# A gated delta-rule layer with an expert layer: filter matrix loaded whole, first inverse on another engine, preparation reordered

## What was changed

The Toeplitz matrix is laid out by numpy ahead of the launch and loaded by one DMA; the memset of its room and the two writes to DRAM are gone. 18 matmuls of ones are put in front of PE's first work. GpSimd writes its mask constants between the two halves of the layer norm's power, and computes the norms' power for k and for q in two instructions. VectorE takes q's transpose ahead of the second half's normalisation, puts off the short filter of pairs 2 and 3, and computes the first pair's inverse. 20 instead of 16 of the 32 long-filter channels stand ahead of the loop; the q and k projection of pair 1 moves from there into the first turn. The matrix of zeros for t_d is stored after the first scores have been sent off. Lines of context are cut.

```diff
@@ -31,7 +31,9 @@
-PADS_READY, ALL_CONSTS = 7, 33
+ONES_READY, PADS_READY, ALL_CONSTS = 1, 7, 33
+WARM = 18
+FIR_FIRST = 20
@@ -75,11 +77,7 @@
-rest = [("fir", channel) for channel in range(DH // 2, DH)]
-for what, count in (("t16", 2), ("t32", 2), ("w", 2)):
-    at = START.index((what, 0)) + 1
-    START[at:at] = rest[:count]
-    del rest[:count]
+rest = [("fir", channel) for channel in range(FIR_FIRST, DH)]
 for items in SCAN[:-1]:
@@ -270,19 +267,9 @@
-            sp.wait_ge(s["zeros_ready"], 1)
-            sp.dma_start(shear_d.rearrange("s (g c) k -> (s g) (c k)", g=4), toep_room[:, :]).then_inc(s["shear_stored"], 16)
-            sp.wait_ge(s["shear_stored"], 16)
-            sheared = bass.AP(shear_d.tensor, 0, [[D * LAGS * C + 1, C], [LAGS * C, D], [1, KL]])
-            sp.dma_start(sheared, flr.partition_broadcast(C)).then_inc(s["shear_stored"], 16)
-            sp.wait_ge(s["zeros_ready"], 2)
-            sp.dma_start(t_d.rearrange("m p j -> p m j"), t16[:, :, :]).then_inc(s["t_zeroed"], 16)
-            sp.wait_ge(s["shear_stored"], 32)
-            for h in range(H):
-                sp.dma_start(toep[C * h:C * h + C, :, :], shear_d[:, C * h:C * h + C, :]).then_inc(s["toep_loaded"], 16)
+            sp.dma_start(toep_room[:, :], toep_in).then_inc(s["toep_loaded"], 16)
             sp.wait_ge(s["ln_ms"], 2)
             sp.dma_start(w2_sb[:], w2.rearrange("e (c p) d -> p (e c) d", p=P)).then_inc(s["expert_loaded"], 16)
-            sp.wait_ge(s["t_zeroed"], 16)
@@ -293,6 +280,11 @@
                                  blocks[k, :, :, HB * k:HB * k + HB]).then_inc(s["a_items"], 16)
+
+                if u == 0:
+                    sp.wait_ge(s["zeros_ready"], 1)
+                    sp.dma_start(t_d.rearrange("m p j -> p m j"), t16[:, :, :]).then_inc(s["t_zeroed"], 16)
+                    sp.wait_ge(s["t_zeroed"], 16)
@@ -323,7 +315,6 @@
             link(pool.memset(ones[:], 1.0))
-            pool.memset(toep_room[:], 0.0).then_inc(s["zeros_ready"], 1)
             link(pool.memset(mh[:], -0.5))
@@ -332,11 +323,12 @@
-            for g in range(2):
+            def ln_power(g):
                 pool.wait_ge(s["ln_ms"], g + 1)
...
+            ln_power(0)
             for z, v in ((neg_low, -1.0), (keep_up, 1.0), (off_up, 1.0), (before, 1.0), (after, 1.0), (id16, 1.0),
@@ -357,15 +349,16 @@
             pool.memset(stats[:], 0.0).then_inc(s["consts_ready"], 1)
+            ln_power(1)
...
                 pool.wait_ge(s["ms_ready"], u + 1)
-                pool.tensor_tensor(rn[:, :, :], ss[:, :, :], mh[:, 0:2 * M].rearrange("p (a m) -> p a m", a=2),
-                                   ALU.pow).then_inc(s["rn_ready"], 1)
+                for a in (1, 0):
+                    pool.tensor_tensor(rn[:, a, :], ss[:, a, :], mh[:, 0:M], ALU.pow).then_inc(s["rn_ready"], 1)
             def first(u):
-                chain = chained(pool, "a1_pool", u, A1_POOL)
+                chain = chained(pool, "a1_pool", u - 1, A1_POOL)
@@ -376,6 +369,8 @@
+                if u == 0:
+                    return
                 pool.wait_ge(s["a_items"], u * 32 + 32)
@@ -453,6 +448,9 @@
+            pe.wait_ge(s["pool_consts"], ONES_READY)
+            for _ in range(WARM):
+                pe.matmul(ps[7][:, 0:P], ones[:], ones[:], start=True, stop=True)
             pe.wait_ge(s["pool_consts"], PADS_READY)
@@ -531,10 +529,9 @@
             pe.wait_ge(s["v_ready"], NPAIR)
-            pe.wait_ge(s["toep_loaded"], 64)
-            for c in range(16):
+            pe.wait_ge(s["toep_loaded"], 16)
+            for c in range(FIR_FIRST):
                 long_filter(c)
-            project(1)
             pe.wait_ge(s["long_ready"], 2)
@@ -634,7 +631,7 @@
                 def project_qk(part):
-                    if b is not None and u is not None:
+                    if u is not None:
                         conv(u, part)
@@ -817,9 +814,8 @@
-            for c in range(2):
+            for c in range(FIR_FIRST // 8):
                 long_out(c)
-            project(1)
@@ -877,7 +873,7 @@
-                    return lambda _: step(u) if b is not None and u is not None else None
+                    return lambda _: step(u) if u is not None else None
@@ -987,9 +983,9 @@
+            normal(0)
             dve.wait_ge(s["early_loaded"], 32)
             dve.wait_ge(s["late_loaded"], 16)
-            normal(0)
             scaled(wkc, wk_sb, 1)
@@ -999,11 +995,15 @@
-                v, f = vf[i % 2], sf[i % 2]
+                v = vf[i % 2]
                 dve.wait_ge(s["v_silu"], i + 1)
...
                 ins.then_inc(s["v_ready"], 1)
+
+            def short_v(i):
+
+                v, f = vf[i % 2], sf[i % 2]
                 dve.wait_ge(s["short_first"], i + 1)
@@ -1025,11 +1025,6 @@
-            def to_hc(u, chain):
-                k_hc(u)
-                q_hc(u)
-                norms(u, chain)
-
             def to_beta(u, chain):
@@ -1037,11 +1032,12 @@
             def normalise(u, chain):
-                dve.wait_ge(s["rn_ready"], u + 1)
+                dve.wait_ge(s["rn_ready"], u * 2 + 1)
                 freed(dve, "moved", u)
...
                 dve.transpose(flat(kq_t[:, 0, :, :]), flat(kn_next[:, :, :]))
+                dve.wait_ge(s["rn_ready"], u * 2 + 2)
                 chain(dve.tensor_tensor(qk_hc[:, 0, :, :], qk_hc[:, 0, :, :],
@@ -1073,22 +1069,44 @@
+            def inverse():
+
+                chain = chained(dve, "a1_dve", 0, A1_POOL)
+                dve.wait_ge(s["a_items"], 32)
+                chain(dve.tensor_tensor(t_it[:, :, :], a_it[:, :, :], id16[:, :, :], ALU.add))
+                for j in range(1, HB - 1):
+                    n = HB - 1 - j
+                    pj = prod[:, 0:n * j].rearrange("p (i k) -> p i k", k=j)
+                    chain(dve.tensor_tensor(pj, a_it[:, j + 1:HB, j:j + 1].to_broadcast([P, n, j]),
+                                            t_it[:, j:j + 1, 0:j].to_broadcast([P, n, j]), ALU.mult))
+                    ins = dve.tensor_tensor(t_it[:, j + 1:HB, 0:j], t_it[:, j + 1:HB, 0:j], pj, ALU.add)
+                    if j < HB - 2:
+                        chain(ins)
+                    else:
+                        ins.then_inc(s["t_items"], 1)
+                chain.end()
+
             first = chained(dve, "a1_vec", 0, A1_VEC)
             k_hc(0)
+            q_hc(0)
             normal(1)
-            q_hc(0)
             norms(0, first)
             project_v(0)
+            short_v(0)
             to_beta(0, first)
...
             project_v(1)
-            project_v(2)
+            short_v(1)
             dve.wait_ge(s["pool_consts"], ALL_CONSTS)
...
             masks(0, first)
+            project_v(2)
             project_v(3)
+            short_v(2)
+            short_v(3)
             norm.end()
+            inverse()
@@ -1103,13 +1121,9 @@
-            dve.wait_ge(s["long_ready"], 2)
-            ahead = chained(dve, "a1_vec", 1, A1_VEC)
-            to_hc(1, ahead)
-
             def body(u, t, b, c):
                 if u is not None:
-                    first = ahead if b is None else chained(dve, "a1_vec", u, A1_VEC)
+                    first = chained(dve, "a1_vec", u, A1_VEC)
                 if t is not None:
@@ -1310,7 +1324,7 @@
-                    return lambda _: step(u, *more) if b is not None and u is not None else None
+                    return lambda _: step(u, *more) if u is not None else None
@@ -1412,8 +1426,11 @@
     taps = np.concatenate([a[n].T.reshape(-1) for n in ("qconv_w", "kconv_w", "vconv_w")])
+    flr = a["fir_long_w"].reshape(D, KL)[:, ::-1]
+    toep = np.stack([np.pad(flr, ((0, 0), (i, LAGS * C - KL - i))) for i in range(C)], axis=1)
+    toep = toep.reshape(H, C, C, LAGS * C).transpose(0, 2, 1, 3).reshape(P, DH * LAGS * C)
     laid = [("x", a["hidden_states"]), ("early", early), ("taps", taps), ("late", late),
-            ("flr", a["fir_long_w"].reshape(D, KL)[:, ::-1]), ("w11", a["W11"]), ("w12", a["W12"]), ("w2", a["W2"])]
+            ("toep", toep), ("w11", a["W11"]), ("w12", a["W12"]), ("w2", a["W2"])]
     nc = bacc.Bacc("TRN2", target_bir_lowering=False, num_devices=1, dynamic_dma_scratch_size=2048)
```

More of the change, by code:

```diff
@@ L99, with build @@
 PATHS = (0, 3, 1, 2)
-def build(nc, x, early, taps_row, late, flr, w11, w12, w2, out):
+def build(nc, x, early, taps_row, late, toep_in, w11, w12, w2, out):
     ctx = ExitStack()
@@ L205, in build @@
         FIR = (2, 3, 5, 6)
-        shear_d = nc.dram_tensor("shear_d", [C, D, LAGS * C], F32).ap()
         a_d = nc.dram_tensor("a_d", [M, P, C], F32).ap()
         t_d = nc.dram_tensor("t_d", [M, P, C], F32).ap()
-        names = """early_loaded late_loaded expert_loaded x_first_loaded x_rest_loaded zeros_ready consts_ready pool_consts shear_stored
+        names = """early_loaded late_loaded expert_loaded x_first_loaded x_rest_loaded zeros_ready consts_ready pool_consts
         toep_loaded t_zeroed w_scaled
@@ L221, in build @@
```

(2 more changed lines are left out.)

## The program it belongs to

```python
def _L0_attn_ref(hidden_states, ...):
    q = _short_conv(hidden_states @ Wq.T, qconv_w).reshape(B, L, H, -1)
    k = _short_conv(hidden_states @ Wk.T, kconv_w).reshape(B, L, H, -1)
    v = _short_conv(hidden_states @ Wv.T, vconv_w).reshape(B, L, H, -1)
    beta = jax.nn.sigmoid(hidden_states @ Wb.T)
    delta, _S = _delta_rule(tr(q), tr(k), tr(v), jnp.swapaxes(beta, 1, 2))
    short = _fir_conv(v, fir_short_w)
    longp = _fir_conv(v, fir_long_w)          # 63 taps for each channel
    ...
    out = sum((probs[..., i, None] * p for i, p in enumerate(paths)))
    out = out * jax.lax.rsqrt(jnp.mean(out * out, -1, keepdims=True) + 1e-05) * onorm_w
    return out.reshape(B, L, -1) @ Wo.T

def _delta_rule(q, k, v, beta, chunk=32):
    q = _l2norm(q)
    k = _l2norm(k)
    ...
    A = jnp.where(tri, 0.0, -jnp.einsum('bhncd,bhnmd->bhncm', kb, k))
    for i in range(1, chunk):
        A = A.at[..., i, :i].add(jnp.einsum('...j,...jk->...k', A[..., i, :], A[..., :, :i]))
    T = A + jnp.eye(chunk, dtype=A.dtype)     # inverse of a unit triangular matrix
    u = T @ v
    w = T @ kb
    # scan over the 8 chunks: u_i = ui - wi @ S; o = qi @ S + attn @ u_i; S = S + ki.T @ u_i

x = x + _L0_attn_ref(_layernorm(x), ...)
x = x + _L0_ffn_ref(_layernorm(x), Wg, W11, W12, W2)
```

## Baseline

| what | value |
|---|---|
| time of three runs, median (lowest to highest) | 457.14 us (452.65 to 457.82) |
| the profiled execution's own time, and its span | 457.45 us, 455.5 us |
| granted TensorE clock, mean | 0.871 of full |
| busy: PE, DVE, ACT, POOL | 347.0, 271.0, 149.0, 100.1 us |
| from the start to 72 us (ahead of the loop): PE, DVE, POOL busy | 48.8, 39.2, 32.3 us |
| 110 to 140 us (30 us): PE, DVE, POOL busy | 15.7, 19.1, 12.2 us |
| store of zeros, write of taps, four loads of the Toeplitz matrix, to landing | 12.4, 15.6, 6.4 us each |

### Profiler output for the unedited kernel

The page is one execution under the profiler, slowest core; times in us unless marked ns, Lnnn a source line. Parts: engine busy times, 40 slices in busy tenths (PEclk is TensorE's granted clock), DMA queues, the critical chain, the costliest instruction groups (busy, mean ns, idle before and its releaser), DMA issues.

```text
span 455.5 us, 14202 instructions
## 1 busy us (share of the span) xinstructions
PE 347.0 (76%) x6328; PEld 256.8 (56%) x6328; DVE 271.0 (60%) x610; ACT 149.0 (33%) x259; POOL 100.1 (22%) x178
## 2 busy tenths in 40 slices
PE   0986884685285797789798868896887979278996
PEld 0443753664224466566576556565775847266885
DVE  3768612037648459573576695749548667567554
ACT  1441632111243261225333513273152345024221
POOL 5282254011451251420020514201200000200000
PEclk9998896557588869798899998899699999788999
DMA  7898214002311001120000011200000000000000
GB/s 242 156 94 201 39 13 118 4 4 43 90 12 26 3 3 20 21 35 1 1 3 2 27 26 14 35 2 3 1 26 3 4 0 0 1 0 23 2 1 23
DMA packets 46956, 15.07 MB, mean 33 GB/s; under 512 B 39600, under 2 KB 45872, under 8 KB 46640
## 3 DMA queue, kind: packets, MB, share of 16 engines
q1 hardware_dynamic: 43744, 12.07, 15.6%
q10 hardware_dynamic: 3152, 2.10, 1.5%
HBM read 9.71 MB, written 5.49 MB: 33 GB/s over the span
## 4 chain that ended last, share of the span: by engine, by line
PE 41%; DVE 25%; POOL 11%; issue 9%; DMA 8%; ACT 4%; SPq 1%; DVEq 0%; ACTq 0%
PE ps L545 14%; PE ps L442 9%; PE ps L584 9%; DVE x L1172 3%; POOL rn L364 2%; POOL prod L385 2%; DMA x_sb<-in_x 2%; POOL g L397 2%; PE ps L613 2%; PE ps L483 2%; DVE v_room L1161 2%; DMA a_it<-a_d 2%; POOL t_it L387 2%; DMA a_d<-a_hc 2%; DMA t<-t_d 1%
## 5 line engine op out<-in xcount | busy, mean ns | idle before, releaser
L1161 DVE TENSOR_TENSOR v_room<-toep_room,ps 128x512 f32<-128x512 f32 x64 | 43.7, 684 | 39.9 <-PE ps L545 20.2
L584 PE MATMUL ps<-w_sb,v_room 128*128 128x128 f32 x512 | 64.7, 281 | 3.1 <-issue 2.2
L584 PEld LDWEIGHTS ps<-w_sb,v_room 128*128 128x128 f32 x512 | 62.9, 196 | 6.3 <-DVE v_room L1161 3.2
L830 ACT ACTIVATE toep_room<-ps 128x512 f32<-128x512 f32 x64 | 38.2, 597 | 81.7 <-PE ps L545 79.1
L545 PE MATMUL ps<-x_hi,w_sb 128*128 128x512 f32 x128 | 62.9, 492 | 2.5 <-ACT toep_room L830 1.4
L545 PE MATMUL ps<-x_lo,w_sb 128*128 128x512 f32 x128 | 53.3, 416 | 0.0
L545 PE MATMUL ps<-x_hi,w_lo 128*128 128x512 f32 x128 | 53.2, 415 | 0.0
L1172 DVE SCALAR_TENSOR_TENSOR x<-ps,rs,x 128x128 f32<-128x128 f32 x128 | 36.0, 343 | 28.4 <-PE ps L584 28.3
L397 POOL TENSOR_TENSOR g<-gm,mh 128x16 f32<-128x16 f32 x4 | 12.8, 3188 | 139.0 <-DVE gm L1273 139.0
L545 PEld LDWEIGHTS ps<-x_hi,w_sb 128*128 128x128 f32 x128 | 26.4, 206 | 12.2 <-ACT toep_room L830 3.2
L442 PE MATMUL ps<-v_hc,toep_room 32*32 32x64 f32 x768 | 25.0, 285 | 6.0 <-issue 4.0
(11 more groups left out here) (195 smaller groups left out, 600.9 us busy)
## 6 DMA issues: line engine op xcount, KB each, us to landing
shear_d<-toep_room SPq DMA_DIRECT2D x1, 1536.0 KB, 12.4
toep_room<-shear_d SPq DMA_DIRECT2D x4, 384.0 KB, 6.4
a_d<-a_hc SPq DMA_DIRECT2D x4, 256.0 KB, 3.2
t<-t_d SPq DMA_DIRECT2D x4, 256.0 KB, 3.3
v_room<-in_w SPq DMA_DIRECT2D x1, 1024.0 KB, 7.5
v_room<-in_w ACTq DMA_DIRECT2D x1, 1024.0 KB, 9.4
out_y<-x ACTq DMA_DIRECT2D x4, 256.0 KB, 2.3
shear_d<-in_flr SPq DMA_DIRECT2D x1, 1008.0 KB, 15.6
```

Source lines behind the costliest of these rows:

```text
L584: ins = pe.matmul(yb[:, P * j:P * j + P], fu[:, e % 2, f, P * j:P * j + P], w2_sb[:, FC * e + f, :], start=(f == 0), stop=(f == FC - 1))
L830: act.activation(sg[:, i % 2, :], ps[GATE[bank_of(p, i)]][:, :], ACT.Silu).then_inc(s["sg_ready"], 1)
L1161: dve.tensor_tensor(fu[:, e % 2, f, :], sg[:, i % 2, :], ps[VALUE[bank_of(p, i)]][:, :], ALU.mult).then_inc(s["fu_ready"], 1)
```

## On the chip

Change in run time: -3.1%.

| | before | after |
|---|---|---|
| median (lowest to highest) | 456.28 us (452.65 to 457.82) | 441.68 us (439.2 to 443.01) |
| ratio of after to before, 95% interval | | 0.9685 [0.9609, 0.976] |
| the profiled execution's own time, its span | 457.45 us, 455.5 us | 440.97 us, 439.2 us |
| granted TensorE clock, mean | 0.871 | 0.908 |
| busy: PE, DVE, ACT, POOL | 347.0, 271.0, 149.0, 100.1 us | 346.5, 277.0, 148.3, 90.5 us |

The changed kernel is 3.15% faster, about 14.4 us. No engine has less to do but GpSimd; what shrank is waiting. Ratios leave single disturbed runs out, so they can differ a little from the quotient of two medians.

The account below looks back on a forecast made before the run. Ahead of the loop, one chain's latency, not an engine's throughput, was taken to set the time. Terms of -12, +2.5 and -1 us made about -10.5 us, so 446.5 us was forecast, range 438 to 455 us.

Parts of the forecast that it names:

- the first link of the mechanism: Ahead of the loop: moving GpSimd's mask constants, with other reordering, sends pair 0's scores off at about 38 instead of 47.1 us.
- The inverse takes 6.5 us on VectorE instead of 10.3 us: First pair's inverse, ahead of the loop: 27 chained VectorE operations at 0.23 us each, 6.5 us, against 10.3 us on GpSimd.
- VectorE begins it near 46.5 us, and t16 lands 12 us earlier: Ahead of the loop: VectorE first finishes v and pairs 2 and 3's short filters; t16 lands at about 59.5 us.
- The Toeplitz building had slack and brings nothing: Preparation ahead of the loop: replacing the building of the Toeplitz matrix brings nothing by itself.
- The projection in the first turn costs 2.5 us net: First turn of the loop: pair 1's projection, moved in where four channels and their gaps leave, is charged 2.5 us.
- A power of 1 us saved in a later pair: In a later pair: splitting the power of k from that of q saves about 1 us.
- The strongest counter-case: First turn: power, transposes and squares delay pair 1's scores and inverse 8 to 10 us; late convolutions take the rest: 458 us.

## Review

### Why the prediction came out as it did

The main cause is the order of the preparation, and in it one placement: GpSimd wrote its mask constants between the two halves' power and the power that normalises k and q, which all that follows for the first pair of sequences (pair 0) waits for. With the constants alone put back behind both powers, the changed kernel took 449.4 us instead of 441.7 us (ratio to before 0.9839 against 0.9685); with the whole old order put back, 448.8 us (0.986). The rest of the change brought the other 6 us, and no single part of it is shown to carry them: putting back the inverse alone, or the projection with 16 channels alone, changed nothing that could be measured, the filter matrix alone brought nothing to the kernel before, and the 18 matmuls of ones were never taken out alone.

The forecast was 446.5 us, in a range of 438 to 455 us. The direction and the first link of the mechanism were right, and the gain, 10.5 us forecast, was 14.4 us. That it came so near is partly luck: in the profiled executions t16 (the first pair's small inverses, loaded back from DRAM) came 2.9 us less early than forecast, and the first turn of the loop, charged with 2.5 us, became 2.8 us shorter; the two errors have opposite signs. Step by step:

- **The power for k and q had its input at 26.9 us and began at 30.6 us because of the constants; the scores would leave at 38 us instead of 47.1 us.** Right: they left at 38.1 us.
- **The inverse takes 6.5 us on VectorE instead of 10.3 us.** It took 7.06 us (48.60 to 55.66 us). The Trainium skill's GPSIMD Engine Reference, section Engine selection, puts GpSimd at about half of VectorE's speed for elementwise work with two inputs; the one operation on 128x256 elements agrees (0.73 against 0.38 us), the chain with the small ones gives 10.3 against 7.1 us, which is less than that.
- **VectorE begins it near 46.5 us, and t16 lands 12 us earlier.** This term was mis-sized: it began at 48.6 us, behind the short filters of pairs 2 and 3, and t16 was used 9.1 us earlier. PE projects v of pair 3 behind the scores, and VectorE can finish that pair only then. Most of that delay was the clock: in the changed kernel's trace PE needed 5.40 us for that projection, at a granted clock of 0.69, after it had stood idle for 0.8 and 1.8 us around the scores; in the trace of the kernel with the projection of pair 1 ahead of the loop it needed 3.70 us at the full clock, and VectorE began the inverse at 46.7 us, as forecast. Most of what the faster engine gives was lost in waiting for it: with the inverse put back on GpSimd, which is idle and began at 46.9 us, the kernel took 441.75 us, the same.
- **The Toeplitz building had slack and brings nothing.** Right: that part alone, put into the kernel before, gave a ratio of 0.9988 [0.9941, 1.0034].
- **The projection in the first turn costs 2.5 us net.** The net went the other way: from t16 to the scores of pair 1 the turn shrank from 38.5 to 35.7 us. With projection and 16 channels put back ahead of the loop, the same stretch took 32.3 us, so having them inside does cost some 3 us there; but the time of that kernel (442.56 us, ratio 0.9662) is not distinguishable from the changed one's. What the forecast had left out is the clock.
- **The clock.** I priced everything at the clock of the rows that I took. The kernel before stood idle on PE for 4.5 us ahead of t16 and then ran 32x32 products at 0.50 from 75 to 95 us; the changed kernel stood idle for 2.8 us, has large projection products in the turn, and ran at 0.87 and 0.84 there. From t16 to the end the profiled executions differ by 7.2 us more (383.9 against 376.7 us). Of this the first turn is 2.8 us, and two later stretches of unchanged work are 4.4 us (at 0.98 instead of 0.91) and 3.5 us (at 0.92 instead of 0.90), while a stretch ahead of these two took 3.5 us more. Later stretches of unchanged work differ by 3 us between executions of kernels with the same time, too, so only the sum should be put down to the change. The Trainium skill's TensorE: Matmul & The Clock Gate, section HAM oscillation, says that waits between bursts of matmuls lower the clock of what follows. The traces agree only in part: with the inverse on GpSimd PE idled 5.4 us before t16 and still had 0.84 and 0.83 in the 20 us after 65 us. No run isolates what raised the clock. It rose in the first turn in every kernel with the projection inside, and stayed at 0.50 in both without it whose PE idled 4.5 us; that the 128x512 products do it is argued and not shown, for in the kernel with the projection ahead, whose PE idled 0.3 us, the turn ran at a mean of 0.79 without them.
- **A power of 1 us saved in a later pair.** Not measured by itself, and no sign of it: with the constants alone put back the kernel was as slow as with the whole old order, the single power included.
- **The strongest counter-case, that pair 1's scores come 8 to 10 us later because of power and transposes:** PE did wait 2.9 us for them in the first turn, and they still left 11.9 us earlier.

What stays open: t16 used at 59.7 us (inverse ahead of the short filters), 60.6 us (projection ahead of the loop), 62.5 us (the changed kernel) and 64.1 us (inverse on GpSimd) gave 441.0, 442.6, 441.7 and 441.75 us, while 66.6 us (constants late) gave 449.4 us, 69.5 us (old order) gave 448.8 us and 71.7 us (before) gave 456 us. Time follows the chain's latency in the large but not microsecond for microsecond, and runs of one kernel that lie up to 8.5 us apart can't tell why.

### What to carry to other kernels

Where an engine with little to do stands on the critical chain, look at what it does just before its link: behind a busy share of 22% stood constants that could have been written at another time and that held the next power back by 3.7 us (by 5.5 us once its input came earlier). Before moving work to a faster engine, ask when that engine is free; a slower, idle one may end at nearly the same time. And a chain ahead of a loop can cost more than its length: the constants alone moved t16 by 4.1 us and the kernel by some 7 us, at a mean clock of 0.886 instead of 0.908; what ties the clock to the later t16 is not shown.

### What the runs showed of the hardware

**A store landed late beside a load from another queue.** The scores' store of pair 1 (256 KB) took 3.7 us to land before and 7.5 us after. In the changed kernel the load of 1 MB from ScalarE's queue had been issued 2.0 us ahead of it. Timeline of after:

```profile
96.24 1.17 ACTq L831 DMA_DIRECT2D v_room<-in_w  x1
...
98.24 0.36 SPq L277 DMA_DIRECT2D a_d<-a_hc  x1
...
105.73 2.14 SPq L281 DMA_DIRECT2D a_it<-a_d  x2
```

Its next link went out 7.5 us later. The lead of the load alone does not decide it: the load had been issued 1.3 us ahead in the kernel before too (108.87 against 110.18 us), where the store took 3.7 us, and 1.0 us ahead in the kernel with the projection put back ahead of the loop, where it took 3.5 us; in the other six traces the lead was 1.0 to 2.0 us and the store took 7.5 to 8.2 us. Little came of it here: from issue of the store to the start of the inverse it was 9.1 us before and 11.9 us after, but to the landing of pair 1's t16 29.0 and 29.3 us, as other links were quicker. The Trainium skill's DMA: Bandwidth & Descriptors, section Issuing engines are not separate DMA queues, says that transfers from different engines' queues run on the same 16 DMA engines and interleave; the late stores agree, and the two early ones show that it need not cost anything.

**A GpSimd multiply more than doubled a VectorE multiply.** Timeline of after:

```profile
28.89 0.68 DVE L1037 TENSOR_TENSOR kn_next<-qk_hc,rn 128x512 f32<-128x512 f32 x1
...
30.88 1.27 POOL L364 TENSOR_TENSOR nbm<-beta,neg_low 128x512 f32<-128x512 f32 x1
30.95 1.75 DVE L1041 TENSOR_TENSOR qk_hc<-qk_hc,rn 128x512 f32<-128x512 f32 x1 [0.63 <-POOL rn L358]
```

Two products of the same shape take 0.68 us beside GpSimd's power and 1.75 us beside GpSimd's multiply of 128x512. In the kernel before, the product beside that multiply took 1.75 us too, and the next one, with GpSimd idle, 0.65 us. The Trainium skill's Advanced Engine Details and Errata, section GPSIMD Details, says that the two engines share a read and a write interface and conflict where VectorE has two SBUF inputs; the multiply agrees, while the power (5.76 us for the two) did not slow the product beside it.

**The warm start does not always warm.** After the same matmuls of ones, the eight matmuls of k's projection took 3.67 us in the traces of the changed kernel and of the one with late constants, about 5.4 us in three others and 6.16 us in the one with the inverse on GpSimd. Without the ones they took 6.00 us in the kernel before and 5.37 us in the one with only the filter matrix changed, so in four of six traces nothing is left that the ones can be shown to bring. The scores left between 37.6 and 38.9 us all the same, in the four kernels with the whole new order. The Trainium skill's TensorE: Matmul & The Clock Gate, section What's actually happening, says that the number of matmuls at the low clock varies between runs of one kernel; the traces agree.
